# Weight tile 0 scaled ahead, the first mask in two pieces, and tile 0 of the combined weight in three f32r passes

### What does this kernel compute?

```python
lora_delta = lora_B @ lora_A * (32.0 / 64)
cb = codebook / clip(max(abs(codebook)), 1e-08)      # 32 codes, not sorted
scale = exp(scale_log)                               # one for each row and group of 128
normalized = (weight + lora_delta).reshape(O, I // 128, 128) / scale
thresholds = (cb[:-1] + cb[1:]) * 0.5
quantized = cb[searchsorted(thresholds, normalized, side='left')]
w_eff = (quantized * scale).reshape(O, I) + lora_delta
c = x @ w_eff.T
x = x + einsum('bsi,oi->bso', c, dequantized_4bit_weight) + bias
# second block: x + ffn(cond(x)), cond with a gathered low-rank adapter,
# ffn = (silu(h @ Wg.T) * (h @ Wu.T)) @ Wd.T with 1792 hidden units
```

### What does the change do?

- Tile 0 of the weight is multiplied by 1/scale on ACT as soon as it has landed, and the low-rank product is added by DVE in four pieces of 128 columns, each with its own factor (`add_scaled`). Before, DVE added and ACT scaled the sum.
- The mask of the first jump is made for tile 0 and tile 1 by themselves (`compare_first`), and PE takes them one by one. The mask of the looped jump is made in two pieces for the high half.
- The list of jumps is made with other steps: thresholds straight from PSUM, one product and one count fewer on DVE, one sum more, and the number of jumps on POOL.
- At t = 0 the combined weight takes three f32r products like the other tiles. For this `w2t_high(0)` and `w01_high(0)` come onto ACT's list, and `w2t_low(0)` and `w01_low(0)` onto DVE's; `w2t_low(1)` and `w01_low(1)` move ahead of `dequantised(2)`.

The diff, cut to its core:

```diff
-            [("w2t_hi", [P, KT - 1, D], F32R), ("w2t_lo", [P, KT - 1, D], F32R)],
+            [("w2t_hi", [P, KT, D], F32R), ("w2t_lo", [P, KT, D], F32R)],
             [("bd_hi", [P, NG, D], F32R), ("bd_lo", [P, NG, D], F32R)])
...
             act.wait_ge(s["rscale_made"], 1)
-            by_scale(0)
+            act.activation(lscale[:, :], rscale[:, 0:CG], ACT.Copy, scale=LORA0).then_inc(s["lscale_made"], 1)
+            act.wait_ge(w0_in[0], 16)
+            for g in range(CG):
+                at = slice(g * P, (g + 1) * P)
+                act.activation(w0[:, 0, at], w0[:, 0, at], ACT.Copy, scale=rscale[:, g:g + 1]).then_inc(s["w0_scaled"], 1)
             act.wait_ge(con_in, 16)
...
             by_scale(2)
             by_scale(3)
             act.wait_ge(s["more_made"], 1)
-            more = act.value_load(njump[0:1, 0:1], min_val=1, max_val=MORE_MAX)
-            with act.Fori(0, more) as j:
-                diagonal(j + FIXED)
+            more = act.value_load(njump[CODES - 1:CODES, 0:1], min_val=1, max_val=MORE_MAX)
             for t in range(KT):
                 lora_scaled(t)
+            with act.Fori(0, more) as j:
+                diagonal(j + (FIXED + 1))
 
             def w2t_high(t):
 
...
@@ -368,9 +379,11 @@
 
             act.wait_ge(s["base_made"], 1)
             coded(0)
+            w2t_high(0)
             coded(1)
+            act.wait_ge(s["high_used"], more + 4)
+            w01_high(0)
             w2t_high(1)
-            act.wait_ge(s["high_used"], more + 4)
             w01_high(1)
             coded(2)
             w2t_high(2)
...
             halved = code[:, 0:CODES]
             dve.wait_ge(s["codes_made"], 1)
+            codes_out = bank[3][:, 0:CODES]
+            pairs = bass.AP(codes_out.tensor, codes_out.offset, [codes_out.ap[0], [1, CODES - 1], [1, 2]])
+            bound_made = mark(dve.tensor_reduce(bound[:, 1:CODES], pairs, AX_X, ALU.add))
             dve.tensor_copy(code[:, :], bank[3][:, 0:CODES + 1]).then_inc(s["code_read"], 1)
-            dve.wait_ge(s["code_read"], 1)
-            bound_made = mark(dve.tensor_tensor(bound[:, 1:CODES], halved[:, 0:CODES - 1], halved[:, 1:CODES], ALU.add))
-            step_made = mark(dve.tensor_tensor(step[:, 0:CODES - 1], halved[:, 1:CODES], halved[:, 0:CODES - 1],
-                                               ALU.subtract))
...
-            fbound_made = mark(dve.tensor_tensor(fbound[:, :], bound[:, 1:CODES + 1], fresh[:, :], ALU.mult))
-            diagonal_sum(rank, 0, fresh, C_TRI)
-            after(fbound_made)
-            picked = mark(diagonal_sum(bound_c, 2, fbound, C_ID))
-            after(rhalf_made)
-            count_made = mark(dve.tensor_reduce(peak[:, :], fresh[:, :], AX_X, ALU.add))
-            after(picked)
+            diagonal_sum(rank, 0, fresh, C_TRI).then_inc(s["rank_made"], 1)
+            owned = mark(diagonal_sum(own_rank, 3, fresh, C_OWN))
+            dve.wait_ge(s["rank_made"], 1)
             iota = con[0:CODES, C_IOTA:C_IOTA + CODES]
-            dve.tensor_scalar(place[:, 0:CODES], iota, rank[:, 0:1], bound_c[:, 0:1], ALU.is_equal, ALU.mult)
-            dve.tensor_scalar(place[:, CODES:2 * CODES], iota, rank[:, 0:1], step_c[:, 0:1], ALU.is_equal,
-                              ALU.mult).then_inc(s["place_made"], 1)
-            after(count_made)
-            dve.tensor_scalar(njump[:, :], peak[:, :], -float(FIXED), 1.0, ALU.add, ALU.max).then_inc(s["more_made"], 1)
+            dve.tensor_scalar(place[:, CODES:2 * CODES], iota, rank[:, 0:1], step_c[:, 0:1], ALU.is_equal, ALU.mult)
...
             def add_lora(t):
 
                 dve.wait_ge(w0_in[t], 16)
                 dve.wait_ge(s["delta_made"], t + 1)
-                return dve.scalar_tensor_tensor(out=q[:, t, :], in0=delta[t][:, :], scalar=LORA0, in1=w0[:, t, :],
-                                                op0=ALU.mult, op1=ALU.add).then_inc(s["q_sum"], 1)
+                dve.scalar_tensor_tensor(out=q[:, t, :], in0=delta[t][:, :], scalar=LORA0, in1=w0[:, t, :],
+                                         op0=ALU.mult, op1=ALU.add).then_inc(s["q_sum"], 1)
+
+            def add_scaled(t):
+
+                dve.wait_ge(s["delta_made"], t + 1)
+                for g in range(CG):
+                    at = slice(g * P, (g + 1) * P)
+                    dve.wait_ge(s["w0_scaled"], g + 1)
+                    ins = dve.scalar_tensor_tensor(out=q[:, t, at], in0=delta[t][:, at], scalar=lscale[:, g:g + 1],
+                                                   in1=w0[:, t, at], op0=ALU.mult, op1=ALU.add)
...
+
+            def compare_first(t):
+
+                parity, place_of = RING_LOW[0]
+                dve.tensor_scalar(above[:, parity, place_of.start + t, :], q[:, t, :], jump[:, 0:1], None, ALU.is_gt
+                                  ).then_inc(s["above_first"], 1)
 
             def compare_low(e):
...
                     tile, tile, rscale[:, t * CG:(t + 1) * CG].unsqueeze(2).to_broadcast([P, CG, P]), ALU.mult))
 
-            add_lora(0)
+            dve.wait_ge(s["lscale_made"], 1)
+            add_scaled(0)
             add_lora(1)
...
@@ -654,8 +683,6 @@
             dve.wait_ge(s["jump_hi_made"], 1)
             dve.tensor_tensor(jump_lo[:, :], jump[:, CODES:2 * CODES], jump_hi[:, :].bitcast(F32), ALU.subtract
                               ).then_inc(s["jump_lo_made"], 1)
-            after(second_scaled)
-            dve.wait_ge(s["q_made"], 1)
             def dequantised(t):
...
+                dve.wait_ge(s["w2t_hi_made"], t + 1)
+                dve.tensor_tensor(w2t_lo[:, t, :], w2t[:, t, :], w2t_hi[:, t, :].bitcast(F32), ALU.subtract
                                   ).then_inc(s["w2t_lo_made"], 1)
 
             dve.wait_ge(s["jump_read"], 2)
-            compare_low(0)
+            dve.wait_ge(s["q_sum"], 1)
+            compare_first(0)
+            after(second_scaled)
+            compare_first(1)
             compare_low(1)
             dve.wait_ge(s["more_made"], 1)
-            more = dve.value_load(njump[0:1, 0:1], min_val=1, max_val=MORE_MAX)
+            more = dve.value_load(njump[CODES - 1:CODES, 0:1], min_val=1, max_val=MORE_MAX)
...
             add_lora(3)
-            compare_low(3)
             compare_low(4)
             after(code0_made)
             dve.tensor_scalar(base0[:, :], scale[:, :], code0[:, 0:1], None, ALU.mult).then_inc(s["base_made"], 1)
...
             def w01_low(t):
 
-                dve.wait_ge(s["w01_hi_made"], t)
...
             dve.wait_ge(s["levels"], 1)
             dequantised(0)
             compare_high(3)
+            with_lora(0)
             compare_high(4)
-            with_lora(0)
+            w2t_low(0)
+            dve.wait_ge(s["high_used"], more + FIXED)
+            w01_low(0)
             levels(1)
             dve.wait_ge(s["levels"], 2)
             dequantised(1)
             with_lora(1)
+            w2t_low(1)
+            w01_low(1)
+            dve.wait_ge(s["high_used"], more + (2 + FIXED))
             dequantised(2)
-            w2t_low(1)
-            dve.wait_ge(s["high_used"], more + (2 + FIXED))
-            w01_low(1)
             with_lora(2)
             w2t_low(2)
+            w01_low(2)
             dequantised(3)
-            w01_low(2)
             with_lora(3)
             w2t_low(3)
             w01_low(3)
...
-            pe.matmul(bank[0][:, :], idle[:, 0:P], idle[:, :], start=True, stop=True).then_inc(s["more_low"], 1)
+
+            def add_first(t):
+
+                pe.wait_ge(s["above_first"], t + 1)
+                parity, place_of = RING_LOW[0]
+                for part in range(2):
+                    pe.wait_ge(s["diag_first"], part + 1)
+                    mm = pe.matmul(acc[t][:, :], diag_fixed[:, 0, part, :], above[:, parity, place_of.start + t, :],
+                                   start=(part == 0), stop=False, skip_group_check=True)
+                return mm
...
-                pe.wait_ge(s["above_low"], e + 1)
+            add_first(0)
+            add_first(1).then_inc(s["low_used"], 1)
+            for e in range(1, FIXED):
+                pe.wait_ge(s["above_low"], e)
                 add_fixed(e, (0, 1), RING_LOW, "low_used")
             with pe.Fori(0, more) as j:
...
-                    pe.wait_ge(s["quant"], 1)
-                    pe.wait_ge(s["w2t_made"], 1)
                     pe.wait_ge(s["dsb_made"], KT)
-                else:
-                    pe.wait_ge(s["w2t_lo_made"], t)
-                    pe.wait_ge(s["w01_lo_made"], t)
+                pe.wait_ge(s["w2t_lo_made"], t + 1)
+                pe.wait_ge(s["w01_lo_made"], t + 1)
                 for k in range(KT):
                     at = slice(k * P, (k + 1) * P)
-                    if t == 0:
-                        pe.matmul(wc[k][:, :], w01[:, 0, at], w2t[:, 0, :], start=True, stop=False)
-                    else:
-                        mm = three(wc[k][:, :], w01_hi[:, t, at], w01_lo[:, t, at],
```

(130 more changed lines are left out.)

### What does the profiler show before the change?

One profiled execution on the slowest core, in us unless ns is written; L12 is line 12 of the kernel. 1 busy time (PEld: TensorE's weight loads), 2 busy tenths in 40 slices (PEclk: granted clock), 3 DMA queues, 4 the chain that ended last, 5 costly groups with the idle time before them and its releaser, 6 DMA issues.

```text
span 245.2 us, 3384 instructions
## 1 busy us (share of the span) xinstructions
PE 239.9 (98%) x1106; PEld 195.9 (80%) x1106; DVE 113.4 (46%) x221; ACT 109.6 (45%) x210; POOL 19.4 (8%) x31
## 2 busy tenths in 40 slices
PE   7899999999999999999999999999999999999995
PEld 3476788889888888888888888888888888888894
DVE  4999899696213224322222433226333332222345
ACT  2695987643225135433443344334433443344230
POOL 1455455000000000000000000000000000000000
PEclk9999999999999999999999999999999999999999
DMA  6997229990000000000000000001300000000005
GB/s 179 262 307 248 67 55 359 402 309 3 0 0 3 0 0 0 0 3 0 0 0 0 0 0 0 0 0 46 127 1 0 0 0 0 0 0 3 0 0 171
DMA packets 10863, 15.58 MB, mean 64 GB/s; under 512 B 3620, under 2 KB 6692, under 8 KB 10852
## 3 DMA queue, kind: packets, MB, share of 16 engines
q1 hardware_dynamic: 9732, 13.77, 17.5%
q0 software_dynamic: 832, 1.57, 2.0%
q10 hardware_dynamic: 288, 0.11, 0.2%
HBM read 13.35 MB, written 2.10 MB: 63 GB/s over the span
## 4 chain that ended last, share of the span: by engine, by line
PE 95%; DVE 2%; ACT 1%; issue 0%; DVEq 0%; ACTq 0%
PE bank L1029 20%; PE bank L1028 20%; PE bank L1072 10%; PE bank L1074 10%; PE bank L952 9%; PE bank L953 9%; PE bank L954 9%; PE bank L917 4%; PE bank L969 1%; PE bank L1060 1%; PE bank L1062 1%; PE bank L1044 1%; PE bank L1043 1%; PE bank L877 1%; PE bank L926 1%; DVE above L611 1%
## 5 line engine op out<-in xcount | busy, mean ns | idle before, releaser
L1029 PE MATMUL bank<-c_lo,gu_w 128*128 128x512 f32 x216 | 84.0, 389 | 0.0
L1028 PE MATMUL bank<-c_hi,gu_w 128*128 128x512 f32 x216 | 84.0, 389 | 0.0
L820 DVE TENSOR_TENSOR h<-gact,bank 128x512 f32<-128x512 f32 x27 | 18.6, 689 | 85.4 <-PE bank L1029 84.4
L1028 PEld LDWEIGHTS bank<-c_hi,gu_w 128*128 128x128 f32 x216 | 40.6, 188 | 8.4
L1029 PEld LDWEIGHTS bank<-c_lo,gu_w 128*128 128x128 f32 x216 | 40.6, 188 | 8.4
L1072 PE MATMUL bank<-h_hi,d_w 128*128 128x512 f32 x104 | 40.5, 389 | 0.0
L1074 PE MATMUL bank<-h_lo,d_w 128*128 128x512 f32 x104 | 40.5, 389 | 0.0
L474 ACT ACTIVATE gact<-bank 128x512 f32<-128x512 f32 x27 | 16.2, 599 | 43.1 <-PE bank L1029 43.1
L480 ACT ACTIVATE h_hi<-h 128x512 fp32r<-128x512 f32 x27 | 17.1, 632 | 40.8 <-DVE h L820 40.8
L824 DVE TENSOR_TENSOR h_lo<-h,h_hi 128x512 fp32r<-128x512 f32 x27 | 18.7, 693 | 9.8 <-ACT h_hi L480 9.8
L1074 PEld LDWEIGHTS bank<-h_lo,d_w 128*128 128x128 f32 x104 | 19.5, 188 | 4.1
(11 more groups left out here) (149 smaller groups left out, 310.7 us busy)
## 6 DMA issues: line engine op xcount, KB each, us to landing
x<-in_x SPq DMA_DIRECT2D x4, 512.0 KB, 13.3
wg_raw<-in_wg SPq DMA_DIRECT2D x1, 1792.0 KB, 8.8
wu_raw<-in_wu SPq DMA_DIRECT2D x1, 1792.0 KB, 13.3
wd_raw<-in_wd SPq DMA_DIRECT2D x1, 1792.0 KB, 19.1
out_t<-x SPq DMA_DIRECT2D x7, 256.0 KB, 2.2
w<-in_w SPq DMA_DIRECT2D x4, 256.0 KB, 4.7
w_raw<-in_w SPq DMA_DIRECT2D x1, 1024.0 KB, 16.9
q<-in_q SPq DMA_DIRECT2D x1, 512.0 KB, 7.5
```

The lines of the kernel that those rows point to most:

```text
L820: dve.tensor_tensor(h[:, parity, :], gact[:, parity, :], bank[2 * parity + 1][:, :], ALU.mult).then_inc(s["h_made"], 1)
L1028: pe.matmul(bank[2 * parity + part][:, :], w, c_hi[:, k, tok], start=(k == 0), stop=False)
L1029: mm = pe.matmul(bank[2 * parity + part][:, :], w, c_lo[:, k, tok], start=False, stop=(k == KT - 1))
```

### How fast was the old version?

| | before |
|---|---|
| time, median of 3 executions | 246.94 us (246.86 to 247.71) |
| time of the profiled execution | 246.85 us |
| its span | 245.2 us |
| PE busy | 239.9 us, 98% |
| DVE busy | 113.4 us, 46% |
| ACT busy | 109.6 us, 45% |
| POOL busy | 19.4 us, 8% |
| mean granted clock of PE | 0.998 of full |

### What was predicted before the run?

PE was taken to set the time almost everywhere, waiting for others only up to the combined weight. Masks -0.7, product -0.7 and waiting +1.4 to +1.8 gave 0.0 to +0.4 us: 246.9 us, range 246.0 to 247.9.

### Did it help?

The kernel now needs 0.52% more time.

| | before | after |
|---|---|---|
| time, first comparison, median | 246.92 us (8 executions, 246.85 to 247.71) | 248.69 us (8 executions, 247.87 to 252.66) |
| ratio, first comparison | | 1.0052 (95% interval 1.0039 to 1.0066) |
| time, second comparison, on another occasion, median | 247.01 us (17 executions, 246.84 to 247.73) | 249.07 us (6 executions, 247.85 to 252.80) |
| ratio, second comparison | | 1.006 (1.004 to 1.008) |
| span of the profiled execution | 245.2 us | 251.0 us (252.66 us); second one 247.4 us (249.07 us) |

The kernel became slower by 0.5 to 0.6%, some 1.3 to 1.5 us.

A forecast was written before the change was run, and what follows sets the result against it.

The forecast's parts named there:

- the scaling ahead and the split masks bring PE's masks to an end 0.7 to 1.0 us earlier: Ahead of the combined weight: scaling tile 0 early takes 1.28 us of ACT out of the jumps' way; masks end 0.7 to 1.0 us earlier.
- where 0.6 was forecast: Start of the masks, behind the jump list: about 0.6 us earlier than before.
- the passes take 0.7 us off PE's product: PE's product at t = 0: from 3.43 us to 12 matmuls of 0.23, or 2.7 us, 0.7 us less.
- the last operand of tile 0 at 22.0 us, PE's start at 22.1, tile 1 at 25.4 and x's product near 34.2: Combined weight to x's product: tile 0 starts near 22.1 instead of 22.4, tile 1 25.4; wc_lo's first tile ends near 34.2.
- over half a microsecond: PE ahead of tile 0: waits this long for the split operands, time that the masks had won.
- 1.4 to 1.8 was forecast: Chain up to x's product: waiting on ACT and DVE adds +1.4 to +1.8 us.
- The strongest way to slower: Four weight tiles: ACT and DVE alternation sets the pace, x's product 1.3 us late, 248.2 us; slower by over 0.5%: 0.09.

### Why was the prediction wrong?

**Main cause.** The kernel became slower because the three f32r passes need tile 0's operands split, and these splits stand on DVE ahead of tile 1's work, while one of their inputs, `w01_high(0)`, comes late on ACT. DVE needs 3.09 us from its last mask to the low-rank add of tile 1, where it needed 1.32; about 0.8 us of the 1.77 is absorbed by slack behind the last tile, and x's product starts 1.0 to 1.1 us later after the same point. From there to the end nothing is lost or won (213.1 us against 213.0), but for some long executions that the last section tells of. With the splits left out and tile 0 back in float32, all else of the change kept, the kernel took 247.13 us against 247.01 before (ratio 1.0007, 0.9993 to 1.002), while the whole change stood at 1.006 (1.004 to 1.008).

**The forecast had the scaling ahead and the split masks bring PE's masks to an end 0.7 to 1.0 us earlier: this step failed, and it is the larger part of the miss.** They ended 0.06 us earlier. Two executions have the jump list at the same moment (7.31 us before; 7.29 us with the whole change but without the passes). Before, lines of DVE and of PE:

```profile
...
19.07 1.41 DVE L625 TENSOR_SCALAR above<-q,jump 128x1024 fp32r<-128x1024 f32 x2
20.40 0.68 DVE L695 TENSOR_TENSOR w<-w,dsb 128x512 f32<-128x512 f32 x1
...
```

```profile
...
10.78 5.24 PE L917 MATMUL bank<-above,diag_fixed 128*128 128x512 f32 x20 [0.91 <-DVE above L611]
...
```

Without the passes:

```profile
...
9.30 1.08 DVE L628 TENSOR_SCALAR above<-q,jump 128x512 fp32r<-128x512 f32 x2
...
19.76 0.69 DVE L723 TENSOR_TENSOR w<-w,dsb 128x512 f32<-128x512 f32 x1
20.36 0.75 DVE L650 TENSOR_SCALAR above<-q,jump 128x1024 fp32r<-128x1024 f32 x1
...
```

```profile
...
10.13 1.17 PE L940 MATMUL bank<-above,diag_fixed 128*128 128x512 f32 x4 [0.50 <-DVE above L628]
...
```

The first masks did start earlier, by 0.40 us on DVE (9.30 against 9.70, where 0.6 was forecast), and PE's first mask product by 0.65 (10.13 against 10.78). But PE's masks ended at 22.20 against 22.26. Two things in the traces took the lead back, and no run separates them. The pieces cost DVE what the start had won: the first masks took 1.08 us in two pieces (0.94 in other executions), where one whole mask is 0.74, and the looped one 0.87 instead of 0.74, so that DVE's lead shrank to 0.12 us by the low mask of the loop (14.43 against 14.55) and to nothing behind its high pieces (15.88 and 15.88). And PE, which still began its high half 0.35 us ahead (17.33 against 17.68), then waited for the last mask: DVE now makes it behind tile 0's low-rank add, at 20.36, where before all masks were done when that add started at 20.40. A second pair says the same: with the jump list at 8.61 (the kernel before with only the passes) and 8.60 (the whole change), DVE's first masks started 0.19 us earlier (10.36 against 10.55) and its mask work ended 0.22 us later (22.11 against 21.89). The forecast had no term for the pieces or the new order.

**The forecast had the passes take 0.7 us off PE's product: right in the main, and not cashed.** Four float32 products held PE for 3.4 us; the twelve passes took 2.8 us (24.11 to 26.93). In the changed kernel PE stood still for 1.02 us between 20 and 36 us, where it had been busy throughout.

**The forecast had the last operand of tile 0 at 22.0 us, PE's start at 22.1, tile 1 at 25.4 and x's product near 34.2: the moments failed, the distances between them held.** In two traces of the changed kernel the starts were 23.35 and 24.11 for tile 0, 26.73 and 27.43 for tile 1, 35.26 and 35.97 for x's product, with the jump list 0.44 and 1.29 us later than before. PE stood still 0.73 and 0.67 us ahead of tile 0, as forecast ("over half a microsecond"); tile 1 came 3.3 to 3.4 us after tile 0 (forecast 3.3) and x's product 8.5 us after tile 1 (forecast 8.8). From the end of PE's masks (22.45 and 23.04) to x's product the changed kernel took 12.8 and 12.9 us, against 11.6 before (22.26 to 33.87). By the terms of the forecast that is 0.6 less for the product and 1.8 to 1.9 more of waiting, where 1.4 to 1.8 was forecast. With 0.06 in place of 0.7 for the masks the sum is about +1.2 us, near the 1.3 to 1.5 of the ratios; the forecast's was 0.0 to +0.4.

That the waiting came so near is in part luck, because one piece of it had no term. ACT's loop of diagonals had been moved behind the scaling of the low-rank part, with its index raised by one. It is not the same work in another place but a further round, which waits for PE. Taking it out of the changed kernel shortened the stretch from DVE's last mask to x's product by 0.4 to 0.5 us. The other piece is DVE's wait for ACT's `w01_high(0)` (0.5 to 0.6 us), with `levels(1)`, which needs nothing of it, standing behind; moving `levels(1)` into the wait shortened the same stretch by 0.65 to 0.77 us.

**The strongest way to slower was that coded, add and two splits become the pace of all tiles, each 0.3 us over PE's 2.7, 248.2 us.** The time came out there (248.47 us is the median of the six executions of the first comparison that took under 250 us), the mechanism only in half. The adds of successive tiles are 2.79 us apart, 0.1 over PE's pace and not 0.3, and they were so before as well (25.16 and 27.95 us). The loop through ACT and DVE did not get slower; it started later, and its pace is no faster than PE's, so a late start is not made up within it.

**What stays open.** From the jump list to x's product the changed kernel takes 0.8 to 0.95 us more than before; its fastest execution is 1.0 us above the fastest before (247.85 and 246.84). The ratios say 1.3 to 1.5. The rest, about 0.3 to 0.5 us, lies within what the early part of the kernel varies by from one execution to the next. Of the passes' cost on the kernel before, 0.6 us, there is one trace, and the times of that version (ratio 1.0009, 0.9963 to 1.0055) don't settle it. In the pair of executions with the jump list at 8.6 us the whole change started x's product 0.60 us later than the passes alone did; 0.4 to 0.5 of it is the further round, and DVE's later end of the masks, 0.22 us, may be the rest.

### What carries over to other kernels?

PE at 98% busy does not make PE work the price of a stage: an exchange of PE time for conversions on engines that feed PE pays only where they have slack, and here DVE had none between its last mask and tile 1. Follow the fed engine's list over the whole pipeline fill: a loop through two engines with the pace of PE (2.79 us against 2.7) carries a late start to its end, and here only the slack behind it took 0.8 us of 1.8 back. A mask that is cut in two costs its engine more than the whole one (0.87 us against 0.74), so the earlier start has to be worth more than that. When a loop is moved and its first round unrolled, count its rounds again, and look at what each waits for; the further round cost nothing until other work was placed behind it.

### What did the runs show of the hardware?

The early part varied between executions: the jump list reached PE at 7.29 to 10.22 us in eight profiled ones, and 0.85 and 0.90 us apart in two pairs of the same kernel. Four float32 passes of 512 columns for the low-rank product took 2.86 us in one execution (the changed kernel) and 1.95 us in another (the same with tile 0 in float32) with the same instructions:

```profile
...
5.81 2.86 PE L926 MATMUL bank<-lora 128*128 128x512 f32 x4
...
```

```profile
...
5.41 1.95 PE L921 MATMUL bank<-lora 128*128 128x512 f32 x4
...
```

In the slow one the passes started at 5.81, 6.66 and 7.51 us, 0.85 apart; later in the same kernels they are 0.43 apart. That is the ratio of the two levels of PE's clock, 1.2 and 2.4 GHz, although the profile gives a granted clock of 1.00 for the stretch. PE had run idle matmuls from 1.3 us on in both. The Trainium skill, "TensorE: Matmul & The Clock Gate", section "What's actually happening", says that the moment at which the clock rises varies from run to run; the traces agree, with full pace reached near 6 us in one and near 8 us in the other. The Trainium skill gives the spread there as ±500 ns; here the two moments lie some 2 us apart, and the measurement decides.

In the first profiled execution of the changed kernel (252.66 us) the third gather of adapter rows held POOL for 8.39 us. POOL's and ACT's timelines:

```profile
...
37.80 8.39 POOL L270 DMA_INDIRECT bd_raw<-in_lora_b,row  x1 [0.30 <-issue]
...
```

```profile
...
51.60 0.63 ACT L414 ACTIVATE bd_hi<-bd_raw 128x512 fp32r<-128x512 f32 x1 [7.47 <-DMA bd_raw<-in_lora_b,row]
...
```

ACT's conversion waits 7.47 us for it, and PE later 2.27 us. In the second trace the same gather took 1.31 us. The value recurs (8.40 us) in two other traces of versions with the three passes, and in none of the three traces without them. These three are the profiled executions of over 252 us, in which the kernel took 217.4 us from the start of x's product to its end; the other five, with gathers of 1.30 to 1.49 us, took 213.0 to 213.1. And such long executions come only with the passes: of 26 executions of kernels that have them eight took 251.8 us or more, of 47 without them none took over 248.8. So the passes bring this about too, in some executions and by over 4 us, beyond the 0.5 to 0.6% of the ratios. How they do it is open. DVE was busy with two-operand subtractions nearly all the while. The Trainium skill, "GPSIMD Engine Reference", section "Key points", says that POOL shares its SBUF interfaces with VectorE and contends with DVE instructions that have two SBUF inputs. No run here shows that this is the cause; the gather also ran at 1.30 to 1.49 us beside the same subtractions.
